# A four-layer graph network on eight cores: separate score banks, deeper buffers and new orders of the steps

**Trace summary.** One profiled execution on the slowest core, in us unless ns is written; L12 is line 12 of the kernel. 1 busy time (PEld: TensorE's weight loads), 2 busy tenths in 40 slices (PEclk: granted clock), 3 DMA queues, 4 the chain that ended last, 5 costly groups with the idle time before them and its releaser, 6 DMA issues.

```text
span 256.3 us, 8735 instructions; the slowest of 8 cores (253.4 to 256.3 us)
## 1 busy us (share of the span) xinstructions
PE 242.3 (95%) x3486; PEld 220.8 (86%) x3486; DVE 185.1 (72%) x399; ACT 165.1 (64%) x440; POOL 89.9 (35%) x111
## 2 busy tenths in 40 slices
PE   7999999999999999999899999999898999799983
PEld 7989899989898899999798899898797899688962
DVE  2487764795798787789696778694769675988452
ACT  3658263929477876388781967978667584637551
POOL 3524485634255501340310713442005151404430
PEclk9999999999999999999999999999999999999999
DMA  5897325312112101301001001001010102011302
GB/s 135 278 252 244 104 69 139 86 49 78 54 33 65 61 5 42 75 13 32 13 3 44 0 4 44 25 18 45 3 42 25 62 3 84 3 41 55 116 1 82
DMA packets 16888, 16.18 MB, mean 63 GB/s; under 512 B 2000, under 2 KB 12368, under 8 KB 16848
## 3 DMA queue, kind: packets, MB, share of 16 engines
q1 hardware_dynamic: 16848, 15.62, 20.8%
HBM read 9.33 MB, written 2.10 MB: 45 GB/s over the span
## 4 chain that ended last, share of the span: by engine, by line
PE 71%; DVE 13%; issue 4%; ACT 4%; DMA 3%; SPq 2%; DVEq 0%; POOL 0%; ACTq 0%; POOLq 0%
PE banks L1104 12%; PE banks L1105 10%; PE banks L1106 10%; PE banks L1195 6%; PE banks L1231 6%; PE banks L1167 5%; PE banks L1317 4%; PE banks L1223 4%; DVE weights_B L1037 4%; PE banks L1326 2%; PE banks L1242 2%; SPq L605 2%; DMA inv_wide_B<-inv_B 2%; PE banks L1205 2%; PE banks L1305 2%
## 5 line engine op out<-in xcount | busy, mean ns | idle before, releaser
L745 ACT ACTIVATE banks<-banks 128x512 f32<-128x512 f32 x64 | 33.5, 583 | 14.6 <-PE banks L1205 14.3
L692 POOL TENSOR_TENSOR ot_lo<-inv_wide_A,ot_hi 128x512 fp32r<-128x512 f32 x8 | 10.4, 1301 | 42.8 <-ACT ot_hi L755 42.8
L686 POOL TENSOR_TENSOR scratch<-inv_wide_B,sum_t 128x512 f32<-128x512 f32 x8 | 10.2, 1276 | 43.2 <-DVE inv_wide_B L1047 32.0
L1009 DVE TENSOR_REDUCE banks<-banks 128x4 f32<-128x512 f32 x32 | 20.4, 687 | 5.4 <-PE banks L1179 5.4
L1037 DVE SCALAR_TENSOR_TENSOR weights_A<-adj_t,banks 128x512 f32<-128x512 f32 x32 | 19.9, 679 | 5.5 <-ACT banks L745 5.3
L1009 DVE TENSOR_REDUCE shift_cols_A<-banks 128x4 f32<-128x512 f32 x32 | 20.1, 678 | 2.8 <-PE banks L1167 2.7
L1037 DVE SCALAR_TENSOR_TENSOR weights_B<-adj_t,banks 128x512 f32<-128x512 f32 x32 | 20.1, 678 | 2.0 <-ACT banks L745 1.6
L1104 PE MATMUL banks<-w_hi_f,xt_hi 128*128 128x258 f32 x64 | 19.3, 302 | 0.6 <-POOL xt_lo L666 0.4
L1104 PE MATMUL banks<-w_hi_v,xt_hi 128*128 128x256 f32 (+1 forms) x64 | 19.4, 303 | 0.0
L1104 PE MATMUL banks<-xt_hi,w_hi_q 128*128 128x256 f32 x64 | 19.0, 296 | 0.0
L1104 PE MATMUL banks<-xt_hi,w_hi_k 128*128 128x256 f32 x64 | 18.9, 295 | 0.0
(11 more groups left out here) (181 smaller groups left out, 768.7 us busy)
## 6 DMA issues: line engine op xcount, KB each, us to landing
scratch<-weights_dram SPq DMA_DIRECT2D x11, 256.0 KB, 6.7
x_t<-x_t_dram SPq DMA_DIRECT2D x8, 256.0 KB, 3.2
x_in<-x_dram SPq DMA_DIRECT2D x8, 256.0 KB, 2.9
inv_wide_A<-inv_A SPq DMA_DIRECT2D x32, 64.0 KB, 2.0
inv_wide_B<-inv_B SPq DMA_DIRECT2D x32, 64.0 KB, 1.9
out_dram<-scratch SPq DMA_DIRECT2D x8, 256.0 KB, 2.1
adj<-adj_dram SPq DMA_DIRECT2D x8, 128.0 KB, 2.7
adj_t<-adj_t_dram SPq DMA_DIRECT2D x8, 128.0 KB, 7.6
```

The costliest lines, as they stand in the source:

```text
L692: pool.tensor_tensor(ot_lo[:, G.odd, :, :].rearrange("p u n -> p (u n)"), inv_wide["A"][:, :, :].rearrange("p u n -> p (u n)"), ot_hi[:, G ...
L745: act.activation(bank[SCORE_BANKS[n]][:, :], bank[SCORE_BANKS[n]][:, :], ACT.Exp, scale=-1.0).then_inc(exped[where], 1)
L1009: dve.tensor_reduce(to, bank[SCORE_BANKS[n]].rearrange("p (u m) -> p u m", u=UNITS), axis=AX.X, op=ALU.min).then_inc(maxed[where], 1)
```

**Old kernel.**

| what | value |
|---|---|
| time, median of 3 runs | 259.15 us (257.68 to 280.49) |
| profiled execution, own time | 258.09 us |
| its span, slowest core | 256.3 us (cores 253.4 to 256.3) |
| TensorE busy | 242.3 us, 95% |
| VectorE busy | 185.1 us, 72% |
| ScalarE busy | 165.1 us, 64% |
| GpSimd busy | 89.9 us, 35% |
| DMA, hardware queue | 15.62 MB, 20.8% of 16 engines' span |
| spread of inv_B, issue to landing | 1.9 us, 32 issues of 64 KB |

**Reference program.**

```python
def attention(q, k, v, bias):                  # per head, q/k/v = linear maps of x
    return softmax(q @ k.T / sqrt(32) + bias) @ v
# layer 0: bias = log(clip(adj, 1e-8)); then x = layer_norm(x + out @ Wo.T + bo) * gamma + beta
# layer 2: bias = a[:, None] + c[None, :] + b_g + log(adj + 1e-9), a = x @ w_g[:D], c = x @ w_g[D:]
#          then x = x + out
# layers 1 and 3:
f = x @ W + b
logits = (f @ w_q + b_q) + (f @ w_k + b_k).T
masked = logits + (1 - adj) * -1e9
masked = where(masked >= 0, masked, 0.01 * masked)
x = x + softmax(masked) @ f
```

**Modification.** Natural scores stay in banks 0 to 3 and transposed scores go to banks 4 to 7; every other step may use any of the eight banks, and a step waits for the last reader of each bank that it overwrites. shift_rows and c_rows become double buffers, and waits on a former reader are put on the fill of the matmul that read the buffer. All five orders are new: on TensorE the next group's natural scores mostly come before the transposed scores of a group, and the loads begin with x_t, q0 and k0. For the last group of stream B the reciprocals are spread by four matmuls with a selection matrix, ScalarE keeps the attention output in SBUF meanwhile, and VectorE makes the last sum and the last low part, which GpSimd made before. WARM has 21 identity matmuls in 6 new places. Of the orders only a few lines are shown.

```diff
-SCORE_BANKS = (0, 1, 2, 3)
+NATURAL_BANKS, TURNED_BANKS = (0, 1, 2, 3), (4, 5, 6, 7)
+SPREAD_BY_PE = ("B", 7)
...
-        (0, "den", "A", 0, 4), (0, "use", "A", 0, 7), (1, "scores", "A", 0, 0), (1, "scores", "A", 1, 0),
-        (1, "scores", "A", 2, 0), (1, "scores", "A", 3, 0), (1, "v", "0", 0, 6), (1, "turn_shift", "A", 0, 5),
-        (1, "scores_t", "A", 0, 0), (1, "scores_t", "A", 1, 0), (1, "scores_t", "A", 2, 0),
-        (1, "scores_t", "A", 3, 0), (1, "scores_t", "A", 4, 0), (2, "q", "0", 0, 4), (2, "v", "0", 0, 6),
-        (0, "out_proj", "0", 0, 5), (2, "k", "0", 0, 7), (1, "den", "A", 0, 4), (1, "use", "A", 0, 5),
...
-        (7, "den", "B", 0, 6), (7, "use", "B", 0, 7), (4, "turn_p", "3", 0, 4), (4, "mix", "3", 0, 5),
-        (5, "turn_p", "3", 0, 6), (6, "fc", "3", 0, 4), (5, "mix", "3", 0, 6), (6, "fc", "3", 1, 5),
-        (6, "mask", "3", 0, 7), (7, "fc", "3", 0, 4), (7, "fc", "3", 1, 6), (7, "mask", "3", 0, 5),
-        (6, "turn_p", "3", 0, 7), (6, "mix", "3", 0, 4), (7, "turn_p", "3", 0, 6), (7, "mix", "3", 0, 5),],
...
+        (1, "scores", "A", 0, 0), (1, "scores", "A", 1, 0), (1, "scores", "A", 2, 0), (1, "scores", "A", 3, 0),
+        (0, "use", "A", 0, 6), (1, "v", "0", 0, 5), (2, "q", "0", 0, 4), (2, "k", "0", 0, 1),
+        (1, "turn_shift", "A", 0, 0), (0, "out_proj", "0", 0, 5), (2, "scores", "A", 0, 0), (2, "scores", "A", 1, 0),
+        (2, "scores", "A", 2, 0), (2, "scores", "A", 3, 0), (1, "scores_t", "A", 0, 4), (1, "scores_t", "A", 1, 4),
+        (1, "scores_t", "A", 2, 4), (1, "scores_t", "A", 3, 4), (1, "scores_t", "A", 4, 4), (3, "k", "0", 0, 0),
...
+        (7, "den", "B", 0, 5), (4, "mix", "3", 0, 7), (7, "use", "B", 0, 1), (7, "spread", "B", 0, 0),
+        (6, "fc", "3", 0, 3), (5, "turn_p", "3", 0, 1), (6, "fc", "3", 1, 5), (5, "mix", "3", 0, 6),
+        (6, "mask", "3", 0, 0), (7, "fc", "3", 0, 1), (7, "fc", "3", 1, 2), (7, "mask", "3", 0, 7),
+        (6, "turn_p", "3", 0, 0), (7, "turn_p", "3", 0, 1), (6, "mix", "3", 0, 0), (7, "mix", "3", 0, 7),],
...
+        (4, "mix", "3", 0), (5, "inv", "3", 0), (7, "scale", "B", 0), (7, "sum", "2", 0), (7, "turn_x", "3", 0),
+        (6, "mask", "3", 0), (5, "mix", "3", 0), (6, "leak", "3", 0), (7, "mask", "3", 0), (6, "inv", "3", 0),
         (7, "leak", "3", 0), (7, "inv", "3", 0), (6, "mix", "3", 0), (7, "mix", "3", 0),],
...
+        (0, "load", "x_t", 0), (0, "weight", "q0", 0), (0, "weight", "k0", 0), (0, "load", "cols", 0),
+        (0, "weight", "f1_rows", 0), (0, "load", "adj", 0), (1, "load", "x_t", 0), (0, "weight", "f3", 0),
...
 WARM = {
-    (1, "turn_shift", "A", 0): 4, (2, "turn_shift", "A", 0): 6, (3, "den", "A", 0): 1, (0, "mix", "1", 0): 1,
-    (6, "den", "A", 0): 2, (1, "turn_shift", "B", 0): 6, (0, "fc", "3", 0): 2, (2, "den", "B", 0): 4,
-    (4, "den", "B", 0): 1, (7, "turn_shift", "B", 0): 3, (5, "mask", "3", 0): 5, (4, "turn_p", "3", 0): 5,
-    (4, "mix", "3", 0): 4, (6, "mask", "3", 0): 2, (7, "fc", "3", 0): 7, (7, "mask", "3", 0): 2,
-    (6, "turn_p", "3", 0): 1, (6, "mix", "3", 0): 2, (7, "mix", "3", 0): 2,
+    (0, "q", "0", 0): 1, (2, "mix", "3", 0): 2, (5, "mask", "3", 0): 1, (7, "mask", "3", 0): 2,
+    (6, "turn_p", "3", 0): 8, (7, "turn_p", "3", 0): 7,
 }
...
+def last_reader(key, g, dve_step, b):
     name, where, n = key
     stream = STREAM.get(where)
     if name == "scores":
-        return ("maxed_A", HALF * (g + 1)) if where == "A" else ("moved_ready_B", g + 1)
+        return ("maxed_A", HALF * g + NATURAL_BANKS.index(b) + 1) if where == "A" else ("moved_ready_B", g + 1)
     if name == "scores_t":
-        return f"weighed_{where}", HALF * (g + 1)
+        return f"weighed_{where}", HALF * g + TURNED_BANKS.index(b) + 1
     if (name, where) in PRODUCT_READERS:
         return "setup_dve", max(dve_step[reader] for reader in PRODUCT_READERS[name, where])
     return {"turn_shift": lambda: (f"shift_ready_{where}", g + 1),
-            "use": lambda: (f"ot_ready_{where}", g + 1),
+            "use": lambda: ("kept", 1) if (where, g) == SPREAD_BY_PE else (f"ot_ready_{where}", g + 1),
             "den": lambda: (f"inverted_{where}", g + 1),
+            "spread": lambda: (f"ot_ready_{where}", g + 1),
             "v": lambda: (f"v_ready_{stream}", V_PARTS[stream] * g + n + 1),
             "q": lambda: (f"qt_ready_{stream}", KT * (g + 1)),
...
-            self.count[key, g], self.before[key, g] = counts[b], last.get(b, (None, None))
-            last[b] = (key, g)
+            self.count[key, g] = counts[b]
+            self.before[key, g] = [(*last[c], c) for c in banks_of(key[0], b) if c in last]
+            last.update((c, (key, g)) for c in banks_of(key[0], b))
     def after(self, G, *key):
         return self.count[key, G.no]
-    def former(self, G, *key):
+    def formers(self, G, *key):
         return self.before[key, G.no]
...
-        shift_rows = {s: sb(f"shift_rows_{s}", [P, UNITS, P], F32R) for s in "AB"}
+        shift_rows = {s: sb(f"shift_rows_{s}", [P, 2, UNITS, P], F32R) for s in "AB"}
...
-        c_rows = sb("c_rows", [P, P], F32R)
+        c_rows = sb("c_rows", [P, 2, P], F32R)
...
-            if former is not None:
-                semaphore, value = last_reader(former, g, dve_step)
+            drained = {}
+            for former, g, b in fills.formers(G, *key):
+                semaphore, value = last_reader(former, g, dve_step, b)
+                drained[semaphore] = max(value, drained.get(semaphore, 0))
+            for semaphore, value in drained.items():
                 pe.wait_ge(named[semaphore], value)
+
+        def wait_filled(engine, G, back, *key):
+
+            if G.no >= back:
+                engine.wait_ge(filled[BANK[key, G.no - back]], fills.count[key, G.no - back])
         def unit(g, half):
...
+            chosen = chooser[:, :, :].rearrange("p u (r d) -> p u r d", r=HALF)
+            pool.affine_select(out=chosen, in_=chosen, compare_op=ALU.not_equal, fill=1.0, base=0,
+                               pattern=[[-1, UNITS], [-HEAD_DIM, HALF], [0, HEAD_DIM]], channel_multiplier=1
+                               ).then_inc(chooser_ready, 1)
...
-                        act.wait_ge(filled[SCORE_BANKS[0]], fills.after(G, "scores_t", where, UNITS))
-                        act.activation(bank[SCORE_BANKS[n]][:, :], bank[SCORE_BANKS[n]][:, :], ACT.Exp, scale=-1.0
+                        act.wait_ge(filled[TURNED_BANKS[0]], fills.after(G, "scores_t", where, UNITS))
+                        act.activation(bank[TURNED_BANKS[n]][:, :], bank[TURNED_BANKS[n]][:, :], ACT.Exp, scale=-1.0
...
-                        G.wait_former(act, exped[s], HALF, 2)
+                        wait_filled(act, G, 2, "scores_t", s, UNITS)
...
+                    elif name == "keep":
+                        use_bank = BANK[("use", where, 0), G.no]
+                        act.wait_ge(filled[use_bank], fills.after(G, "use", where, 0))
+                        act.wait_ge(x3_ready, G.no)
+                        act.activation(inv_wide[where][:, :, :].rearrange("p u n -> p (u n)"), bank[use_bank], ACT.Copy
+                                       ).then_inc(kept, 1)
...
+                        if (where, G.no) == SPREAD_BY_PE:
+                            other_bank = BANK[("spread", where, 0), G.no]
+                            dve.wait_ge(filled[other_bank], fills.after(G, "spread", where, 0))
+                            dve.wait_ge(kept, 1)
+                        else:
+                            other_bank = BANK[("use", where, 0), G.no]
+                            dve.wait_ge(filled[other_bank], fills.after(G, "use", where, 0))
+                            dve.wait_ge(inv_landed[where], 16 * UNITS * (G.no + 1))
                         flat = inv_wide[where][:, :, :].rearrange("p u n -> p (u n)")
-                        dve.tensor_tensor(flat, flat, bank[use_bank], ALU.mult).then_inc(ot_ready[where], 1)
+                        dve.tensor_tensor(flat, flat, bank[other_bank], ALU.mult).then_inc(ot_ready[where], 1)
+                    elif name == "sum":
+                        dve.wait_ge(ot_ready["B"], G.no + 1)
+                        dve.wait_ge(x3_ready, G.no)
+                        dve.wait_ge(x2_ready, G.no + 1)
+                        G.wait_former(dve, xt_hi_ready["3"], 1, 1)
+                        G.wait_former(dve, x_biased["3"], 1, 1)
+                        G.wait_former(dve, xt_ready["3"], 1, 1)
+                        dve.tensor_tensor(sum_t["3"][:, G.odd, :, :].rearrange("p k n -> p (k n)"),
+                                          inv_wide["B"][:, :, :].rearrange("p u n -> p (u n)"),
+                                          sum_t["2"][:, G.third, :, :].rearrange("p k n -> p (k n)"), ALU.add
+                                          ).then_inc(x3_ready, 1)
+                    elif name == "turn_x" and where != "1":
+                        dve.wait_ge(xt_hi_ready[where], G.no + 1)
```

(163 more changed lines are left out.)

24 lines of the change are left out of this document (removed), and 389 rows, old and new, of the table ORDER.

**Estimate beforehand.** TensorE was taken to bound the kernel, with 27.3 us of its span fillers and idle time. Steady part 8, end 4.2 and head 1, less 0.9, made about 12 us; 11 off 259.15 gave 248 us, range 241 to 257.

**After the run.** Run time went down by 5.6%.

| what | before | after |
|---|---|---|
| median of 4 runs each | 258.44 us (257.68 to 280.49) | 243.71 us (242.57 to 244.36) |
| ratio to before, 95% interval | | 0.9435 (0.9376 to 0.9493) |
| profiled execution, own time | 258.09 us | 243.86 us |
| its span, slowest core | 256.3 us | 242.1 us (cores 236.4 to 242.1) |

The account below looks back on a forecast made before the run.

Parts of the forecast that it names:

- Fillers stand in waits: TensorE's busy time is partly filler: 120 identity matmul instructions, about 0.111 us each, 13.3 us in all, not work of its own.
- The rest of TensorE's work stays: Whole span: apart from 27.3 us of fillers and idle time, TensorE's remaining time, about 229 us, hardly changes.
- The steady waits come from the shared score banks: Steady part: next group's natural scores can't start before transposed ones are weighed, four VectorE passes of 0.68 us after the exponentials.
- The next group's natural scores go ahead of the transposed ones: Steady part: the new order, with separate banks and doubled shift rows, does this; 8 of 12 us expected back.
- Doubled shift rows: Steady part: named with separate banks as what lets the new order win back 8 of 12 us.
- The steady part, 8 of 12 us: Before the last 37 us: about 12 us of fillers and gaps counted, 8 us of them expected back.
- The end, 4.2 us: Last 37 us, with 15 us of fillers and gaps: 2.2 us from the last group's way, some 2 us from the order.
- the last group's path: End: two 1.3 us GpSimd passes become 0.68 us on VectorE, a 1.9 us DMA spread 0.9 us of matmuls: 2.2 us.
- The new matmuls, 0.9 us: End: eight short matmul passes replacing the DMA spread cost about 0.9 us, subtracted from the sum.
- The head, 1 us: Start of the kernel: loads in order of need may gain 1 us.
- The way to the other side, 16 us of new waits for drained banks: All eight banks shared: 16 score rounds each wait 1 us for four drained banks, giving 263 us; slower 0.10.
- Its base of 259.15 us: The time before the change from which the prediction took off 11 us to reach 248 us.

**Why the prediction was right, and which of its steps were not.**

The forecast was 248 us with a range of 241 to 257; it came to 243.7 us.

**The main cause.** TensorE sets the time, and it lost about 27 of 256 us in waits, part of them filled with identity matmuls ("fillers"). The larger part of the gain is that the new orders, together with separate banks for natural and transposed scores, let TensorE go on working where it waited: of 14.4 us on core 4, 10.3 are idle time and fillers that went. Neither half does it. The changed kernel with both kinds of scores sharing four banks again took 270.0 us; the old orders with the banks apart and the other steps spread over all eight took 302.9 us; old with old took 258.4 and new with new 243.7 us. In both mixed kernels the banks of the other steps were assigned anew, and the granted clock was lower (0.962 and 0.954 on the slowest core, 0.992 after the change), so the sizes belong to those kernels. No order tuned for shared banks was tried.

**Fillers stand in waits.** Right: with all 60 fillers taken out of the kernel before it ran 1.7 us slower, not 13 faster. That fewer fillers are left is a consequence, not the cause. Without them the granted clock in the last 25 us was 0.79, against 0.97, and for a while (246 to 248 us) 0.50, the lower of its two levels. The Trainium skill ("TensorE: Matmul & The Clock Gate", Part 1) says that the clock gate has two levels, 1.2 and 2.4 GHz, and sets them by how busy TensorE has been; the trace agrees.

**The rest of TensorE's work stays.** The work did, its time did not. On core 4 busy time less fillers and less the new matmuls (0.111 us an instruction) fell from 228.6 to 224.6 us. The prediction held this constant, and the missing 4.0 us are its largest error.

**The steady waits come from the shared score banks.** Not as it was put. In the kernel before, natural scores (L1167) waited for the weighing of the group before only once, 0.4 us. The waits stood elsewhere, in front of steps that need VectorE's results for the same group: 16 of the 27 fillers of the steady part stood before the row minima are turned and 8 before the denominators (L1231), which need the weighing. TensorE's waits of core 6:

```profile
PE banks L1231 <- DVE weights_B L1037: 2.8, 3, 1.6
...
PE banks L1167 <- DVE weights_B L1037: 0.4, 1, 0.4
```

What the shared banks did, by the runs, was to rule out a better order: with the new order and shared banks TensorE waited 8.4 us for minima and 5.7 us for the weighing in three places each.

**The next group's natural scores go ahead of the transposed ones.** Right in kind, too general in extent. It is so in four of the 15 places where a group follows another, all in the first attention layer. With three of them turned back on TensorE alone the kernel was 4.2 us slower, part of it perhaps because VectorE's order was still made for the other. Stream B has no such place, and yet gained 3.4 us between its first and last group. Which of its moves did that was not isolated; it needs the separate banks, as in the new order with shared banks the natural scores of stream B waited 5.7 us for the weighing.

**Doubled shift rows.** Wrong as a part of the cause: with these buffers single again the time was 243.85 us, unchanged.

**The steady part, 8 of 12 us.** By milestones of core 4 it was 8.7 us from the first reciprocal to the last (3.8 for stream A, 1.5 between the streams, 3.4 for stream B), but that stretch reaches 15 us into what the prediction called the end, so the agreement is partly luck. Counted as the prediction counted, in idle time and fillers, core 4 shows from the first reciprocal to the last 37 us, and in the last 37 us, before (window, its length, then busy time of TensorE first):

```profile
25.71:217.70 191.99, 187.58 (x2856) 170.85 (x2845) 147.05 (x312) 130.06 (x346) 69.62 (x73) 1.00 0.16 45
217.70:254.70 37.00, 31.28 (x393) 27.79 (x392) 23.11 (x49) 19.92 (x65) 10.82 (x9) 1.00 0.15 52
```

and after:

```profile
23.63:203.30 179.67, 175.81 (x2762) 161.75 (x2761) 146.33 (x319) 130.39 (x346) 70.55 (x74) 1.00 0.18 51
203.30:240.30 37.00, 32.42 (x427) 28.35 (x426) 25.94 (x57) 22.96 (x72) 9.35 (x8) 1.00 0.17 61
```

The steady part held 4.4 us of idle time and 54 filler instructions, 10.4 us, and then 3.9 us and no filler: 6.5 us came back, not 8.

**The end, 4.2 us.** The last 37 us held 5.7 us of idle time and 66 filler instructions, 13.1 us, and then 4.6 us and 40, 9.0 us: 4.0 us came back. Of this, the last group's path was priced at 2.2 us and is worth 2.6 (put back alone, it costs that much). The price left out that SyncE issues three DMAs, 0.5 to 0.6 us each, before the last one flies: the spread got 2.7 us shorter, not 1.0.

**The new matmuls, 0.9 us.** Subtracted twice: the 2.2 us of the last group's path already set 0.9 us of matmuls against the DMA.

**The head, 1 us.** 2.1 us up to the first reciprocal, 0.7 of it idle time less fillers. Besides the loads, the first group's low part went from GpSimd to VectorE, which the prediction did not name. How the 2.1 us split between the two was not isolated.

So 6.5, 4.0 and 0.7 us less 0.9 for the new matmuls make 10.3 of core 4's 14.4 us, and the shorter time of the same work 4.0. The prediction's terms made 12.3, rounded down to 11. That its number came near is in part luck: 1.5 us too much in the steady part stood against 4.0 us left out. Its base of 259.15 us was also 0.7 us above the median that the result is compared with.

**The way to the other side, 16 us of new waits for drained banks.** The mechanism exists, but the new orders leave little of it. The largest of TensorE's waits of core 6 after the change:

```profile
PE banks L1218 <- DVE inv_wide_A L1081: 2.5, 2, 2.2
```

It is the mechanism: natural scores of group 7 need bank 0, which holds the attention output of group 5 until a DMA spread has landed. It was 2.5 us in all, not 16. In the old orders with the banks apart the kernel as a whole took 43 us more than before, in such waits and at a lower clock.

**What to carry to other kernels.**

Buffers and the order of in-order queues are one change: test them together, since each half alone, with the other banks assigned anew, made this kernel 11 to 43 us slower than before. Where identity matmuls fill waits, count them as idle time when you judge what is left to win, and don't expect a gain from deleting them. Look at which step TensorE waits for before you name the cause: here the shared banks hardly showed as waits of their own, and yet the order that waited less did not work with them. Small DMAs on the last path cost their issues too; four matmuls with a selection matrix were 2.7 us shorter here.

**What the runs showed that was not expected.**

In the profiled execution the cores of the changed kernel differ by 5.7 us (236.4 to 242.1), against 2.9 before. Its other executions show 2.5 to 5.0 us, and those of the kernel before, run again, 2.1 to 4.9, so the difference is less than this one pair suggests. On the slowest core, the wait for the DMA spread was followed by a stretch at the lower clock. TensorE's timeline, core 6:

```profile
97.16 1.29 PE L1218 MATMUL banks<-kt_A,qt_A 32*128 32x128 f32 x32 [2.21 <-DVE inv_wide_A L1081]
98.38 0.58 PE L1155 MATMUL banks<-w_hi_o,ot_hi 128*128 128x256 f32 x1
98.76 0.42 PE L1156 MATMUL banks<-w_hi_o,ot_lo 128*128 128x256 f32 x1
98.97 0.41 PE L1157 MATMUL banks<-w_lo_o,ot_hi 128*128 128x256 f32 x1
```

Matmuls of 256 columns start 0.21 us apart there and 0.12 us apart elsewhere; the granted clock was 0.76 from 96 to 100 us and 0.50, the lower level (1.2 GHz), from 98.5 to 101.5. Core 1 had no such pause at that point and ended 5.4 us sooner, for most of which the 2.2 us of waiting and the lower clock account (some 2 us by an estimate from the mean clock, 0.992 over 242 us). The change took its fillers out of this stretch; whether one there would pay was not tried.

Also, busy time seems to hide short pauses. On core 6 it fell by 11.2 us, but fillers less new matmuls account for only 78 x 0.111 - 0.9 = 7.8. A matmul of 256 columns lasts 0.28 us in the trace at a pace of 0.12, so pauses of up to about 0.16 us between two don't show as idle. That the remaining 3.4 us (4.0 on core 4) were such pauses is argued, not shown.
